# Norms in two halves with early statistics, another wait for a constant, and another order of transfers, in a four-layer attention and expert kernel

### What is the reference?

```python
# layer 0: a scan over the context, of which only the mean enters
x_t = kv @ W_in.T + b_in;  s_t = sigmoid(decay) * s_(t-1) + x_t
y = Z + mean_t(s_t @ W_out.T + b_out);  out = layernorm(y) * gamma + beta
# FFN 0: 16 experts (176 wide, top 4) and a shared one (352 wide)
y = y + w_e[:, None] * (silu(g) * u @ down.T)
# layer 1: 16 heads, causal softmax attention; FFN 1: 8 experts, top 2, with LoRA terms
# layer 2: one head, with K and V of the new tokens at the end of the context; FFN 2: 32 experts, top 8, rerouted
# layer 3: one head, masked keys; FFN 3: 32 low-rank experts, top 2
```

### What does the change do?

- GpSimd's first wait (`in_const`) is for the identity matrix alone; the load of `iota` counts on `in_gate`, for which VectorE waits later.
- Each norm is done in halves of four batches: `gather(h)`, GpSimd's power and `scaled(name, h)`. Statistics are taken (`take`) right behind the addition that completes a batch of x: in the sum after an FFN (whose additions are now waited for one by one), in the residual of norm n1, and in the loops of the single-head attentions. After layer 1, seven of the eight batches are taken ahead of the last `l1_o`.
- ScalarE rounds the first chunk of weights ahead of the copies of the turned tokens, and GpSimd takes its low half ahead of that of the tokens.
- All 8 `merges` run ahead of the norm's turning on TensorE, in two pairs of banks; before, 2 of them ran behind the router's products.
- The first eight key halves have eight places (four before), so fewer wait for a store.
- SyncE issues the first two loads of FFN 0's weights ahead of the first stores. In FFN 0's loop a key half is stored one chunk later, the merged weights are stored chunk by chunk instead of in two transfers, and the reloads of two key units and the loads of layer 1's values come later.

```diff
-            load("in_const", iota[:, :], d["iota"].partition_broadcast(Q))
+            load("in_gate", iota[:, :], d["iota"].partition_broadcast(Q))
...
+            for c in range(2):
+                sp.dma_start(wraw[c][:, 0:FFN0.cols + D], d["l0_w"][c, :, :]).then_inc(sem(f"l0_w{c}"), 16)
...
+            def other_transfers(c):
+                if c >= 3:
+                    half_out(SPLIT_FIRST + (c - 3) // 2, (c - 3) % 2, split_f[(c - 3) % 2], f"out_f{(c - 3) % 2}")
+                if 2 <= c < 2 + FFN1.C:
+                    n = c - 2
+                    sp.wait_ge(sem("merged"), 2 * n + 2)
+                    sp.dma_start(merged_w[n, :, 0:FFN1.cols], mgu[:, n, :]).then_inc(sem("merged_out"), 16)
+                    sp.dma_start(merged_w[n, :, FFN1.cols:WC], mdn[:, n, :]).then_inc(sem("merged_out"), 16)
...
-            for c in range(FFN0.C):
-                if c >= 2:
-                    sp.wait_ge(sem("ffn_wl"), 2 * FFN0.base + 2 * c - 2)
+            for c in range(2, FFN0.C):
+                sp.wait_ge(sem("ffn_wl"), 2 * FFN0.base + 2 * c - 2)
                 sp.dma_start(wraw[c % 2][:, 0:FFN0.cols + D], d["l0_w"][c, :, :]).then_inc(sem(f"l0_w{c % 2}"), 16)
-                if c >= 2:
-                    half_out(SPLIT_FIRST + (c - 2) // 2, c % 2, split_f[c % 2], f"out_f{c % 2}")
-                first_loads(c)
-            half_out(UNITS - 1, 1, split_f[1], "out_f1")
+                other_transfers(c)
+            for h in range(2):
+                half_out(UNITS - 1, h, split_f[h], f"out_f{h}")
...
-            pool.wait_ge(sem("in_const"), 32)
+            pool.wait_ge(sem("in_const"), 16)
...
             def norm(name):
-                pool.wait_ge(sem("stat"), NORMS.index(name) + 1)
-                ch.link(pool.tensor_scalar(rstd[:, :], mv[:, :, 1], LN_EPS, None, ALU.add))
-                pool.tensor_tensor(rstd[:, :], rstd[:, :], mhalf[:, :], ALU.pow).then_inc(sem("rstd"), 1)
-                pool.wait_ge(sem("rstd"), NORMS.index(name) + 1)
+                for h in range(2):
+                    turn = 2 * NORMS.index(name) + h + 1
+                    b = slice(4 * h, 4 * h + 4)
+                    pool.wait_ge(sem("stat"), turn)
+                    ch.link(pool.tensor_scalar(rstd[:, b], mv[:, b, 1], LN_EPS, None, ALU.add))
+                    pool.tensor_tensor(rstd[:, b], rstd[:, b], mhalf[:, b], ALU.pow).then_inc(sem("rstd"), 1)
+                    pool.wait_ge(sem("rstd"), turn)
...
+            first_weights(FFN1)
             transposed("n4")
             tokens_high(FFN1)
-            first_weights(FFN1)
...
-            for c in range(6):
+            for c in range(FFN1.C):
                 merges(c)
...
+            def take(src, *bs):
+                for b in bs:
+                    add(dve.bn_stats(stat[:, b, :], src[:, b, :]))
+
+            def gather(h):
+                ch.wait()
+                for b in range(4 * h, 4 * h + 4):
                     last = dve.bn_aggr(mv[:, b, :], stat[:, b, :])
-                    if b < B - 1:
+                    if b % 4 < 3:
                         add(last)
                 last.then_inc(sem("stat"), 1)
...
                     else:
-                        add(ins)
-                ch.wait()
+                        link(ins)
+                        take(x, 2 * j, 2 * j + 1)
+                        if j % 2:
+                            gather(j // 2)
...
             transposes("n2")
             router("n2", "l0", FFN0, 0)
-            for c in (6, 7):
-                merges(c)
             ffn(FFN0, "l0")
...
                     dve.tensor_tensor(xb, xb, ps[0:Q, 6, 0:D], ALU.add).then_inc(sem(name + "_ofree"), 1)
+                    dve.wait_ge(sem(name + "_ofree"), b + 2)
+                    add(dve.bn_stats(stat[:, bass.ds(b, 1), :].rearrange("q a s -> q (a s)"), xb))
...
                 middle(B - 2, 0)
+                gather(0)
                 front(B - 1, 1, B // 2)
+                scaled(then, 0)
                 end(B - 2)
...
-            norm("n4")
+            take(x, 0, 1, 2, 3)
+            gather(0)
+            take(x, 4, 5, 6)
+            scaled("n4", 0)
+            l1_o(B - 1)
+            ch.wait()
+            take(x, 7)
+            gather(1)
+            scaled("n4", 1)
```

More of the change, by code:

```diff
@@ L230, in build @@
         orow, krow = (ar(T * u, T) for u in (KEPT - 1, KEPT))
-        split_a = [tl(1083 * i, 1083).bitcast(BF16).rearrange("p (t k) -> p t k", t=3) for i in range(4)]
+        split_a = [t.bitcast(BF16).rearrange("p (t k) -> p t k", t=3) for t in
+                   [tl(1083 * i, 1083) for i in range(4)] + [ar(1083 * i, 1083) for i in range(2)] + [tl(2304 + 1083 * i, 1083) for i in range(2)]]
         split_f = [ar(30400 + 1083 * i, 1083).bitcast(BF16).rearrange("p (t k) -> p t k", t=3) for i in range(2)]
@@ L395, in _ @@
             for n in range(2 * SPLIT_FIRST):
-                half_out(n // 2, n % 2, split_a[n % 4], f"out_a{n % 4}")
+                half_out(n // 2, n % 2, split_a[n], f"out_a{n % 4}")
             def ffn_loads(f, w):
@@ L417, in first_loads @@
                 if c == 9:
-                    sp.wait_ge(sem("kl_done"), 16)
                     for n in range(4):
                         sp.wait_ge(sem(f"out_a{n}"), 64)
+                    sp.wait_ge(sem("kl_done"), 16)
                     load("in_ones", arena[96:97, 0:11552], d["ones"])
-                    for n in range(3):
-                        v_load(sp, 0, n)
                 if 10 <= c < 22:
                     stack_load(sp, 0, (c - 10) // 3, (c - 10) % 3)
-            for c in range(FFN0.C):
-                if c >= 2:
-                    sp.wait_ge(sem("ffn_wl"), 2 * FFN0.base + 2 * c - 2)
+                if c == 11:
+                    sp.wait_ge(sem("merged_out"), 32 * FFN1.C)
@@ L430, in _ @@
+                if 11 <= c < 13:
+                    ct_load("again_ct", c + 3)
+                if c >= 22:
+                    v_load(sp, 0, c - 22)
+            for c in range(2, FFN0.C):
+                sp.wait_ge(sem("ffn_wl"), 2 * FFN0.base + 2 * c - 2)
                 sp.dma_start(wraw[c % 2][:, 0:FFN0.cols + D], d["l0_w"][c, :, :]).then_inc(sem(f"l0_w{c % 2}"), 16)
-                if c >= 2:
-                    half_out(SPLIT_FIRST + (c - 2) // 2, c % 2, split_f[c % 2], f"out_f{c % 2}")
@@ L449, in _ @@
                         v_load(sp, b, s - 1)
-            sp.wait_ge(sem("merged_out"), 32)
+            sp.wait_ge(sem("merged_out"), 32 * FFN1.C)
             sp.wait_ge(sem("l1_pv"), B * SETS + 2)
@@ L524, in norm @@
             def norm(name):
-                pool.wait_ge(sem("stat"), NORMS.index(name) + 1)
-                ch.link(pool.tensor_scalar(rstd[:, :], mv[:, :, 1], LN_EPS, None, ALU.add))
-                pool.tensor_tensor(rstd[:, :], rstd[:, :], mhalf[:, :], ALU.pow).then_inc(sem("rstd"), 1)
-                pool.wait_ge(sem("rstd"), NORMS.index(name) + 1)
+                for h in range(2):
[5 more added lines that the diff above has]
+                    pool.wait_ge(sem("rstd"), turn)
             pool.wait_ge(sem("mhalf_set"), 1)
             def low_halves(f, n):
-                for m in range(DM):
-                    pool.wait_ge(sem("xhi"), DM * n + m + 1)
-                    pool.tensor_tensor(xlo[:, m, :], xnT[:, m, :], xhi[:, m, :], ALU.subtract).then_inc(sem("xlo"), 1)
                 def step(c, k):
@@ L544, in step @@
                             .then_inc(sem("ffn_wl"), 1)
-                f.loop(pool, step)
+                pool.wait_ge(sem("xn"), xn_count(f.norm))
+                step(0, 0)
+                for m in range(DM):
+                    pool.wait_ge(sem("xhi"), DM * n + m + 1)
+                    pool.tensor_tensor(xlo[:, m, :], xnT[:, m, :], xhi[:, m, :], ALU.subtract).then_inc(sem("xlo"), 1)
+                f.loop(pool, step, 1)
             def prepare_queries(b, step):
@@ L594, in _ @@
             low_halves(FFN0, 0)
-            pool.wait_ge(sem("merged_out"), 32)
+            pool.wait_ge(sem("merged_out"), 32 * FFN1.C)
             pool.memset(ot, 0.0).then_inc(sem("value_ones"), 1)
@@ L655, in merge_copies @@
                 act.wait_ge(sem("lora"), c + 1)
-                k = 6 if c >= 6 else 4 + 2 * (c % 2)
+                k = 4 + 2 * (c % 2)
                 act.activation(mgu[:, c, :], ps[:, k, :], ACT.Copy, scale=2.0).then_inc(sem("merged"), 1)
@@ L665, in _, with second_high @@
                 middle_part(n // 2, n % 2, split_a[n])
-            for c in range(6):
-                merge_copies(c)
[L668 to L676, removed]
+            def second_high(*ns):
+                for n in ns:
+                    high_part(n // 2, n % 2, split_a[n])
+            merge_copies(0)
+            merge_copies(1)
+            act.wait_ge(sem("in_ct1"), 32)
+            act.wait_ge(sem("kl_done"), 3)
+            second_high(4, 5)
+            merge_copies(2)
+            merge_copies(3)
+            for n in (2, 3):
```

(108 more changed lines are left out.)

1 line of the change is left out of this document (removed).

### Where does the old version spend its time?

How to read it: one execution, slowest core, us unless ns; L and a number is a source line. 1 busy time by engine, 2 the same in 40 slices (tenths; PEclk the granted TensorE clock), 3 DMA queues, 4 the chain that set the end, 5 groups by cost and what they waited for, 6 DMA issues and landing times.

```text
span 1259.9 us, 25694 instructions
## 1 busy us (share of the span) xinstructions
PE 1024.4 (81%) x8924; PEld 834.6 (66%) x8924; DVE 800.2 (64%) x1472; ACT 512.8 (41%) x1186; POOL 276.8 (22%) x430
## 2 busy tenths in 40 slices
PE   0287898999688799999977969997469999699957
PEld 0066888888366576666657955665359999556546
DVE  6585677777867677887834554343755555667544
ACT  1034555555256566666743420232034444222312
POOL 1012232332133323333213310000123233100021
PEclk9997899999589899999996989998669999899968
DMA  9546547864066777888700352981002213278301
GB/s 321 159 138 192 162 131 196 192 166 107 1 130 133 148 148 155 156 155 161 156 28 25 112 147 84 330 280 73 12 26 62 62 59 110 97 255 286 136 9 35
DMA packets 54641, 168.15 MB, mean 133 GB/s; under 512 B 10625, under 2 KB 29343, under 8 KB 49471
## 3 DMA queue, kind: packets, MB, share of 16 engines
q1 hardware_dynamic: 54592, 167.50, 49.3%
HBM read 145.77 MB, written 21.71 MB: 133 GB/s over the span
## 4 chain that ended last, share of the span: by engine, by line
PE 60%; DVE 19%; issue 7%; DMA 4%; SPq 3%; POOL 3%; ACT 3%; DVEq 0%; ACTq 0%; POOLq 0%
PE ps L898 57%; DVE sb_mx L1564 6%; DMA sb_wraw<-in_l_w 3%; SPq L345 3%; DVE sb_stat L1259 2%; PE ps L943 1%; PE ps L1210 1%; POOL sb_wlo L543 1%; POOL sb_rstd L527 1%; DMA sb_iota<-in_iota 1%; DVE sb_sg L1451 1%; DVE sb_x L1504 1%; DVE sb_hlo L1463 1%; DVE sb_xnT L1319 1%; ACT sb_sg L730 0%
## 5 line engine op out<-in xcount | busy, mean ns | idle before, releaser
L1564 DVE TENSOR_REDUCE sb_mx<-ps 100x1 f32<-100x482 f32 x384 | 224.4, 651 | 68.7 <-PE ps L898 65.8
L543 POOL TENSOR_TENSOR sb_wlo<-sb_wraw,sb_whi 128x512 fp32r<-128x512 f32 (+1 forms) x122 | 133.2, 1093 | 340.9 <-ACT sb_whi L703 174.3
L898 PE MATMUL ps<-sb_arena 128*100 128x256 f32 (+10 forms) x660 | 190.3, 437 | 7.3 <-DVE sb_arena L1606 3.7
L898 PE MATMUL ps<-sb_xhi,sb_whi 128*128 128x400 f32 x472 | 171.1, 363 | 28.9 <-POOL sb_wlo L543 26.0
L898 PE MATMUL ps<-sb_xlo,sb_whi 128*128 128x400 f32 x472 | 168.5, 357 | 0.0
L898 PE MATMUL ps<-sb_xhi,sb_wlo 128*128 128x400 f32 x472 | 167.7, 355 | 0.0
L898 PEld LDWEIGHTS ps<-sb_arena 128*100 128x100 f32 (+4 forms) x660 | 107.4, 172 | 81.3 <-issue 52.3
L898 PE MATMUL ps<-sb_arena,sb_tail 96*100 96x482 bf16 x384 | 138.1, 414 | 24.6 <-DVE sb_mx L1564 21.0
L1451 DVE TENSOR_TENSOR sb_sg<-sb_sg,sb_Wb 128x400 f32<-128x400 f32 x108 | 70.3, 651 | 113.7 <-ACT sb_sg L730 113.4
L898 PE MATMUL ps<-sb_tail,sb_arena 97*128 97x100 bf16 (+3 forms) x2304 | 133.6, 230 | 4.8 <-issue 3.4
L898 PEld LDWEIGHTS ps<-sb_tail,sb_arena 97*128 97x128 bf16 (+3 forms) x2304 | 117.3, 104 | 19.5 <-issue 5.1
(11 more groups left out here) (203 smaller groups left out, 1661.9 us busy)
## 6 DMA issues: line engine op xcount, KB each, us to landing
sb_arena<-in_ctxB SPq DMA_DIRECT2D x16, 1536.0 KB, 10.6
sb_arena<-in_ctxT SPq DMA_DIRECT2D x16, 1444.0 KB, 10.0
sb_wraw<-in_l_w SPq DMA_DIRECT2D x49, 384.0 KB, 4.5
sb_arena<-parts SPq DMA_DIRECT2D x32, 541.5 KB, 6.1
sb_arena<-in_ctxP SPq DMA_DIRECT2D x18, 722.0 KB, 13.0
parts<-sb_arena SPq DMA_DIRECT2D x48, 270.8 KB, 3.8
sb_arena<-in_ctxA SPq DMA_DIRECT2D x24, 512.0 KB, 8.7
sb_arena<-parts SPq DMA_DIRECT2D x32, 361.0 KB, 7.4
```

The lines of the kernel that those rows point to most:

```text
L543: pool.tensor_tensor(wlo[k][:, a:z], wraw[k][:, a:z], whi[k][:, a:z], ALU.subtract)\
L898: return pe.matmul(o, l, r, start=start, stop=stop, **kw)
L1564: dve.tensor_reduce(mx[:, h % GRP, j:j + 1], ps[0:Q, j, 0:AW], AX.X, ALU.max).then_inc(sem("l1_amax"), 1)
```

### What were the times without the change?

| | |
|---|---|
| median of 3 runs | 1260.17 us (1258.44 to 1262.22) |
| profiled execution | 1261.66 us, span 1259.9 us, mean granted clock 0.914 |
| busy: PE, DVE, ACT, POOL | 1024.4 (81%), 800.2 (64%), 512.8 (41%), 276.8 us (22%) |
| chain that ended last | PE 60%, DVE 19%, issue 7%, DMA 4%, SPq 3%, POOL 3%, ACT 3% |

### What was expected?

The prediction took three stretches to carry the sum: the start, FFN 0 with its late weights, and the norms. 22 + 12 + 16 + 1 (earlier first weights) = 51 us less gave 1209 us, range 1194 to 1229.

### Did it help?

The edit saved 4.2% of the run time.

The kernel takes 1206.62 us (median of 4 runs, 1204.62 to 1208.11) against 1259.31 us (median of 4 runs of the kernel before beside it): 52.7 us less, ratio 0.9578, 95% interval [0.9555, 0.9602]. The profiled execution has a span of 1204.5 us (1259.9 before) and a mean granted clock of 0.923 (0.914). The two traces thus lie 55.4 us apart, 2.7 more than the medians: the profiled execution of the kernel before, 1261.66 us, lay 2.4 us above its median. Stretches read from the traces add up to 55.4. "After" is the kernel after the change.

A forecast was written before the change was run, and what follows sets the result against it.

The forecast's parts named there:

- the start: Ahead of the first norm: VectorE stands still 13.45 us; with the new wait the chain behind moves up about 13 us.
- FFN 0's entry: Start of FFN 0's second chunk: some 22 us earlier than 129.49 us, the gain at the first norm included.
- FFN 0's loop: FFN 0, second chunk to sum: storing key halves one chunk later frees the queue for the next load, 12 us.
- norms and first weights of the later layers: After the attentions (n4, n6, n8) 3.5 to 4 us each from the norms; earlier first weights add 1 us.
- the other traffic stays: In FFN 0, transfers besides the key halves' stores stay, so only 12 of the 20 us were counted.
- all 20 us of FFN 0: FFN 0, second chunk to sum: 186 us against about 165 at FFN 2's pace; 12 of 20 us counted as gain.
- Behind an FFN: Norms n3, n5, n7: statistics stay on VectorE and only GpSimd's turn hides, some 1.5 us each.
- The way to the other side: In FFN 0, small stores and key traffic make loads later and PE's clock lower, eating all: 1268 us; chance slower 0.02.

### Why was the prediction right, and which terms were off?

The kernel takes 52.7 us less than before; 51 were forecast. **The main cause is that idle time and serial steps left the chain, not that an engine does less: in the start and FFN 0's entry (22.2 us in the traces), in FFN 0's loop (12.9 us), and around the norms and first weights of the later layers (20.3 us).** The traces' sum is 55.4, since the profiled execution of the kernel before was 2.4 us above its median. Five parts of the change were undone one at a time. All costs of such runs below are differences of ratios to the kernel before, good to some 4 us. They sum to 57.0 us, of which some 5 are costs of one mixture alone; that is near the whole, though nobody put several parts back together.

- **The start, forecast as about 13 us from one wait: right.** GpSimd waited for the load of a constant that the first norm does not need, and VectorE waited 13.45 us for GpSimd. With that wait put back alone the kernel took 1216.59 us (11.2 over the changed one); with it removed alone from the kernel before, 1245.23 us (12.1 under).
- **FFN 0's entry, forecast 22 us with the start, measured 22.2: the size right, what fills it in part argued.** With the wait for the constant put back, the second chunk began 12.8 us later. The norms in halves gave 1.5 us more (whole norms: second chunk at 108.79 us instead of 107.30), which the forecast had not counted. The remaining 8 us the forecast gave to two merges, a wait for stores and the low half of the weights. Putting two merges and the first rounded weights behind the router again took 1219.13 us, 13.0 more than the changed kernel, with the second chunk 13.1 us later; some 5 of these are new costs of that mixture and not of the kernel before, by an estimate from its rows (3.7 us of GpSimd's work pushed behind the late weights, 1.4 us of a first chunk at a lower granted clock), which leaves 8.0 for the merges and the first weights together. The share of each, and of the eight places for key halves, is open. What was not foreseen: the entry is now set by the router on VectorE.
- **FFN 0's loop, forecast 12 us, measured 12.9: the size right by luck, the cause half right.** The forecast laid it all on the queue standing at the stores of key halves and said that "the other traffic stays"; the stores gave half, and the moved traffic, for which it had no term, about made up the rest. With only the stores put back, the kernel lost 8.3 us (5.9 in the trace's stretch); with only the other traffic put back (three value loads at once, the merged weights in two large stores, early reloads) it lost 4.7 us (7.0 in the trace of its slowest execution, some 6 of them at one load of weights that landed after 11.10 us). The Trainium skill, in "DMA: Bandwidth & Descriptors", section "Anatomy of one DMA — SWDGE (gpsimd) path", says that a wait on a semaphore happens on the issuing sequencer before the transfer is dispatched and never in the DMA engines. The traces agree for transfers that SyncE issues, with 108.0 us of waits at the stores in the first of these two runs and 41.2 in the changed kernel.
- **That not all 20 us of FFN 0 would come back: right.** From the second chunk to the sum 172.8 us are left of 185.7, where FFN 2's pace would give some 165. The chain's loads of weights are gone, but for 16 chunks it still steps through ScalarE, VectorE and GpSimd's low half, 6.98 us apart; and the chunks that TensorE alone paces take 6.84, more than the 6.7 of the FFN 2 that the forecast reckoned with (153.26 us for 822 matmuls, 36 a chunk).
- **The norms and first weights of the later layers, forecast 17 us, measured 20.3: mis-sized.** Forecast were 3.5 to 4 us behind each attention and 1 us for the first weights; the stretches from an attention's last sum to the FFN's sum gained 5.5, 5.7 and 4.2, 15.4 in all. With the norms whole and all else as changed they gained 1.7, 0.2 and 0.1. So the first weights and the order around them are worth at most 2.0, nearly all in FFN 1, where 1.3 of it is a shorter run of the same products (46.61 us against 47.89 before, granted clock 0.97 against 0.94); the halves are worth 3.8, 5.4 and 4.1, 13.4 in all. TensorE's products on the turned tokens start 4.4 us nearer to the last sum in each; and FFN 2's products ran 1.0 us shorter than with whole norms (152.01 against 153.00 us, granted clock 0.99 against 0.98), which the forecast did not have.
- **Behind an FFN, forecast 1.5 us each, measured 3.0, 0.9 and 1.0.** The statistics still stand on VectorE between the additions and only GpSimd's turn is hidden. The 3.0 lie over layer 1's attention; with whole norms it took the same time (339.2 us against 339.1), and layer 1's attention varied by 2 us between kernels in which nothing of it differs, so the halves are not shown to gain there. The norms whole, and all else as changed, took 1225.24 us, 19.8 more, of which some 2 are a lower granted clock in layer 2.
- **The way to the other side, 1268 us, did not come, and that figure had no sum behind it.** Loads of weights land sooner (median 3.1 us against 4.9), and TensorE's granted clock over FFN 0's loop is 0.99 against 0.97: fewer gaps, not more pressure.

### What carries over to other kernels?

A semaphore that counts several loads makes its waiter wait for the last of them: give a constant that nobody on the chain needs a count of its own, and look at an engine's first instruction for its idle time. On a queue that issues in program order, put a transfer that waits for fresh work behind the next load that the chain needs (worth 8.3 us here), and look where large transfers are bunched ahead of such a load (here one load landed after 11.10 us behind three of them). Take a norm's statistics where each piece of its input is made; behind a loop with idle time on VectorE this removes nearly all of them, behind a sum on VectorE it only moves them.

### What did the runs show that was not expected?

GpSimd's power took 1.04 us for 100 x 4 elements (826.79 us) and 1.68 us for 100 x 8 in the kernel before: two halves cost 0.4 us more than the whole, and it pays only since the first half lies in idle time. The same instruction on 100 x 4 also took 1.57 us (79.48 us) and 2.43 us (30.93 us), both times beside VectorE's work on tiles of the keys (128 x 722 and 128 x 1444), as the addition ahead of the second did (1.47 us at 29.37 us, 0.23 at 27.69); whether VectorE's work is the cause was not tried.

Layer 1's attention took 327.2 us after the change, but 324.9 us with the wait for iota put back, though nothing in it differs. Two stretches of both, from the changed kernel and then from that run (us, busy and instructions by engine, PEclk, DMA share, GB/s):

```profile
355.00:420.00 65.00, 56.88 (x998) 43.23 (x996) 43.62 (x81) 36.32 (x102) 16.92 (x44) 0.86 0.62 124
420.00:619.20 199.20, 180.12 (x3614) 136.37 (x3614) 150.52 (x286) 131.21 (x372) 64.36 (x163) 0.99 0.70 139
```

```profile
368.60:433.60 65.00, 55.34 (x1024) 41.81 (x1023) 46.52 (x86) 38.37 (x108) 17.75 (x47) 0.95 0.69 135
433.60:630.50 196.90, 178.07 (x3595) 134.97 (x3592) 148.25 (x284) 129.70 (x367) 63.98 (x162) 0.99 0.69 138
```

In the same 65 us of the attention the granted clock was 0.86 in one and 0.95 in the other, and TensorE issued 998 and 1024 products. Why the clock fell lower in one was not tried, and that it alone makes the 2.3 us is not shown. A gain ahead of this stretch can arrive 2 us larger or smaller at its end, and differences of that size between two traces are not put down to the change here.
